# An adapter, attention and feed-forward block on one core: the split of maxima moved ahead of a staging copy, first value products halved, and the work ahead of the first scores re-ordered

### Which function is being tuned?

```python
# layer 0: an adapter whose weights depend on the condition (a hyper network)
dWd = ((h_lang @ Wdd.T + bdd) * DELTA_SCALE).reshape(B, BN, D)
dWu = ((h_lang @ Wdu.T + bdu) * DELTA_SCALE).reshape(B, D, BN)
down = relu(einsum('bld,bnd->bln', x, Wd + dWd) + bd)
x = x + einsum('bln,bdn->bld', down, Wu + dWu) + bu
# layer 1: 16 heads of 8; _ada_rmsnorm(x) = gamma * x * rsqrt(mean(x * x) + eps) + beta
h = _ada_rmsnorm(x, t, attn_gamma_w, attn_beta_w)
q, k, v = split(h @ W_q.T), split(h @ W_k.T), split(h @ W_v.T)
attn = softmax(scale * einsum('bnqd,bnkd->bnqk', q, k), axis=-1)
x = x + a_alpha * (einsum('bnqk,bnkd->bnqd', attn, v) merged @ W_o.T)
...
# then a gated feed-forward layer, a quantised one, and a layer norm
```

### What was edited?

- GpSimd: from group 1 on, the split of pair 2g+2 stands between the staging of tile 2 and that of tile 3; the split of pair 2g+3 stays behind the latter.
- The value products of tile 0 of a group are issued in two halves of 256 columns, as those of the other tiles already are.
- Ahead of the first scores: the four pieces of the second hyper product follow each other (they had the condition columns and x transposes before the last); down product and rectifier work in halves; the transposes of the normalised rows wait row tile by row tile and go to two banks, whose evacuation is shared by VectorE and ScalarE; several small steps change places or banks; the last lay-out of pair 1 and the value products of batch 0 come behind the first two score products.

```diff
@@ -102,8 +102,9 @@
         OT_BANK = bank[6]
         WO_BANK = ((bank[1], bank[2], bank[0], bank[3]), (bank[1], bank[2], bank[3], bank[4]))
         def l0_bank(b, t):
-            return bank[3 if b else t // 2]
-
+            return (bank[t // 2], bank[(3, 7)[t // 2]])[b]
+
+        L0_HALVES = ((bank[4], bank[6]), (bank[4], bank[5]))
         QT_BANK = [bank[1 + n % 2] for n in range(B * NT - 1)] + [bank[0]]
 
         ident = sb("ident", [P, P])
@@ -414,9 +415,9 @@
                 pool.wait_ge(S["m_hi"], pair + 1)
                 pool.tensor_tensor(part[:, :, 1, :], mx, part[:, :, 0, :], ALU.subtract).then_inc(S["m_split"], 1)
 
-            def stage_values(g, first=False):
-                for kc in range(NT):
-                    if not first:
+            def stage_values(g, kcs=range(NT)):
+                for kc in kcs:
+                    if g:
                         pool.wait_ge(S["pv_done"], 4 * g - 3 + kc)
                     pool.tensor_copy(Vst[:, kc, :, 0:DH + 1], Vaug[:, g, kc, :, :]).then_inc(S["v_staged"], 1)
 
@@ -438,14 +439,16 @@
             split_max(1)
             split_second(0)
             pool.wait_ge(S["v_evac"], 1)
-            stage_values(0, first=True)
+            stage_values(0)
             split_second(1)
             split_max(2)
             split_max(3)
             for g in range(1, G):
-                stage_values(g)
+                stage_values(g, range(NT - 1))
                 if g < G - 1:
                     split_max(2 * g + 2)
+                stage_values(g, (NT - 1,))
+                if g < G - 1:
                     split_max(2 * g + 3)
                 if g == 4:
                     pool.wait_ge(S["ld_rows"], 16 * 4)
@@ -509,16 +512,16 @@
             def transpose_small(half):
                 pe.wait_ge(S[f"ld_ws{half}"], 16 * 4)
                 if half:
-                    pe.wait_ge(S["wb_ready"], 2 * B)
+                    pe.wait_ge(S["qkvo_evac"], 4)
                 for n in range(4):
-                    last = pe.transpose(bank[(7, 3)[half]][0:C, n * P:(n + 1) * P], small_w[:, 4 * half + n, :], ident[:, :])
+                    last = pe.transpose(bank[(7, 6)[half]][0:C, n * P:(n + 1) * P], small_w[:, 4 * half + n, :], ident[:, :])
                 last.then_inc(S["ws_tr"], 1)
 
 
             def condition_columns(half):
                 pe.wait_ge(S["ws_evac"], half + 1)
                 for n in range(4 * half, min(4 * half + 4, N_COLS)):
-                    last = pe.matmul(bank[(7, 1)[half]][:, n * B:(n + 1) * B], small_wT[:, n, :], condT[0:C, :],
+                    last = pe.matmul(bank[(7, 6)[half]][:, n * B:(n + 1) * B], small_wT[:, n, :], condT[0:C, :],
                                      start=True, stop=True)
                 last.then_inc(S["cols_mm"], 1)
 
@@ -564,44 +567,45 @@
             def l0_down(b):
                 pe.wait_ge(S["wb_ready"], B)
                 pe.wait_ge(S["x_evac"], b + 1)
-                pe.matmul(bank[4 + b], wbT[:, 0, b, :], xT[:, b, :], start=True, stop=True).then_inc(S["down_mm"], 1)
-
-            def l0_up(b):
+                for half in range(2):
+                    at, end = L // 2 * half, L // 2 * (half + 1)
+                    pe.matmul(L0_HALVES[b][half][:, 0:L // 2], wbT[:, 0, b, :], xT[:, b, at:end], start=True, stop=True
+                              ).then_inc(S["down_mm"], 1)
+
+            def l0_up(b, half):
                 pe.wait_ge(S["wb_ready"], 2 * B)
-                pe.wait_ge(S["down_relu"], b + 1)
-                if b:
-                    pe.wait_ge(S["ws_evac"], 2)
-                for t in range(NT):
+                pe.wait_ge(S["down_relu"], 2 * b + half + 1)
+                for t in (2 * half, 2 * half + 1):
                     last = pe.matmul(l0_bank(b, t)[:, t * D:(t + 1) * D], downT[:, b, t * P:(t + 1) * P], wbT[:, 1, b, :],
                                      start=True, stop=True)
-                    if t % 2:
-                        last.then_inc(S["up_mm"], 1)
+                last.then_inc(S["up_mm"], 1)
 
             def transpose_qkvo():
                 pe.wait_ge(S["ld_qkvo"], 16 * 4)
-                pe.wait_ge(S["l0_sum"], 1)
+                pe.wait_ge(S["down_relu"], 2)
                 for n in range(4):
                     last = pe.transpose(bank[6][:, n * P:(n + 1) * P], qkvo[:, n, :], ident[:, :])
                 last.then_inc(S["qkvo_tr"], 1)
 
-            for k in range(PIECES):
-                hyper_product(0, k)
+            hyper_product(0, 0)
+            hyper_product(0, 1)
+            transpose_small(0)
+            hyper_product(0, 2)
+            hyper_product(0, 3)
             transpose_l0()
             hyper_transpose(0)
-            transpose_small(0)
-            hyper_product(1, 0)
-            hyper_product(1, 1)
-            hyper_product(1, 2)
+            for k in range(PIECES):
+                hyper_product(1, k)
+            transpose_x(0)
+            hyper_transpose(1)
+            pe.wait_ge(S["l0_sum"], 1)
+            l0_down(0)
+            l0_up(0, 0)
+            l0_up(0, 1)
+            transpose_x(1)
+            transpose_qkvo()
             condition_columns(0)
-            transpose_x(0)
-            hyper_product(1, 3)
-            l0_down(0)
-            hyper_transpose(1)
-            transpose_x(1)
-            l0_up(0)
-            transpose_qkvo()
             l0_down(1)
-            transpose_small(1)
 
             def feed_forward_weights(f):
                 if f == 0:
@@ -638,8 +642,10 @@
 
 
             def norm_transpose(stage, b, to):
-                pe.wait_ge(S["xn_done"], NT * (B * stage + b + 1))
                 for t in range(NT):
+                    if stage == 0 and t == NT // 2:
+                        to = bank[3]
+                    pe.wait_ge(S["xn_done"], NT * (B * stage + b) + t + 1)
                     last = pe.transpose(to[:, t * P:(t + 1) * P], xnorm[:, b, t, :], ident[:, :])
                 last.then_inc(S["norm_tr"], 1)
 
...
@@ -664,6 +670,8 @@
             def value_products(b):
                 if b:
                     ring_free(pe, ("values",))
+                else:
+                    pe.wait_ge(S["cols_ready"], 2)
                 to = ring_bank(("values",)) if b else bank[6]
                 for t in range(NT):
                     last = pe.matmul(to[:, t * D:(t + 1) * D], hT[:, b, t * P:(t + 1) * P], qkvoT[:, 2, :],
@@ -672,38 +680,37 @@
 
             def lay_out(pair, o):
                 first = pair == 0
-                if first and o == 0:
-                    pe.wait_ge(S["x1_done"], NT * B)
+                if first:
                     pe.wait_ge(S["choose_ready"], 2 * len(TERMS))
+                    pe.wait_ge(S["ff_evac"], 1)
                 if not first:
                     ring_free(pe, ("x", pair, o))
-                to = bank[2 + o] if first else ring_bank(("x", pair, o))
+                to = bank[(2, 0)[o]] if first else ring_bank(("x", pair, o))
                 for i, of in enumerate((S["qk_hi"], S["qk_lo"])):
                     pe.wait_ge(of, o + 1)
                     last = pe.matmul(to, choose[:, o, i, pair, :], parts[:, o, i, :], start=i == 0, stop=i == 1)
                 last.then_inc(S["first_mm" if first else "ring_filled"], 1)
 
             norm_transpose(0, 0, bank[2])
-            feed_forward_weights(0)
-            l0_up(1)
             for o in range(2):
                 queries_or_keys(0, o)
-            condition_columns(1)
-            value_products(0)
+            feed_forward_weights(0)
+            transpose_small(1)
             lay_out(0, 0)
+            l0_up(1, 0)
             lay_out(0, 1)
+            l0_up(1, 1)
             lay_out(1, 0)
-            lay_out(1, 1)
 
 
             def scores_for_max(n):
                 if n >= 2:
                     pe.wait_ge(S["s_maxed"], n - 1)
                 elif n == 0:
-                    pe.wait_ge(S["ff_evac"], 1)
-                    pe.wait_ge(S["cols_ready"], 2)
                     pe.wait_ge(S["q_first"], 1)
                     pe.wait_ge(S["k_first"], 1)
+                elif n == 1:
+                    pe.wait_ge(S["x1_done"], NT * B)
                 pair, t = divmod(n, NT)
                 if t == 0 and 0 < pair < LAID:
                     pe.wait_ge(S["ring_done"], TURN["x", pair, 1] + 1)
@@ -758,7 +765,7 @@
                 at, end = (0, L) if half is None else (L // 2 * half, L // 2 * (half + 1))
                 for j in range(GH):
                     mm = pe.matmul(OT_BANK[VW * j:VW * (j + 1), at:end], Vst[:, c, j, :], probs[:, c % 2, j, at:end],
-                                   start=c == 0, stop=c == NT - 1, tile_position=(0, VW * j), skip_group_check=True)
+                                   start=c == 0 and half != 1, stop=c == NT - 1, tile_position=(0, VW * j), skip_group_check=True)
                 if half != 0:
                     mm.then_inc(S["pv_done"], 1)
 
@@ -791,13 +798,12 @@
```

(79 more changed lines are left out.)

### What did one profiled run look like?

How to read it: one execution, slowest core, us unless ns; L and a number is a source line. 1 busy time by engine, 2 the same in 40 slices (tenths; PEclk the granted TensorE clock), 3 DMA queues, 4 the chain that set the end, 5 groups by cost and what they waited for, 6 DMA issues and landing times.

```text
span 202.2 us, 3779 instructions
## 1 busy us (share of the span) xinstructions
PE 177.0 (88%) x1269; PEld 88.8 (44%) x1269; DVE 148.1 (73%) x273; ACT 134.0 (66%) x299; POOL 56.6 (28%) x153
## 2 busy tenths in 40 slices
PE   0589979699999998989989898999999999999950
PEld 0257656244343333433433333363536664844530
DVE  2767465997668998787887899649946733399995
ACT  2011575979779676877877788768564465779891
POOL 8996100086210101111013111105500213001663
PEclk9999999999999999999999999999999999999985
DMA  4999615995996000000000000000000000000002
GB/s 145 350 393 333 162 60 160 293 223 157 294 244 146 0 3 5 1 1 6 2 2 4 1 2 6 2 6 0 0 3 2 0 0 0 0 0 3 0 2 105
DMA packets 7821, 15.74 MB, mean 78 GB/s; under 512 B 1210, under 2 KB 3194, under 8 KB 7546
## 3 DMA queue, kind: packets, MB, share of 16 engines
q1 hardware_dynamic: 7546, 15.37, 25.5%
q0 software_dynamic: 256, 0.13, 0.3%
HBM read 10.68 MB, written 4.72 MB: 76 GB/s over the span
## 4 chain that ended last, share of the span: by engine, by line
PE 62%; DVE 14%; issue 11%; ACT 5%; DMA 4%; POOL 2%; SPq 1%; DVEq 0%; POOLq 0%; ACTq 0%
PE bank L760 12%; PE bank L730 11%; PE bank L988 7%; PE bank L841 6%; PE bank L718 5%; DVE maxes L1478 5%; DMA hyper<-in_L_cond_Wdd 4%; PE bank L541 3%; PE bank L962 3%; PE bank L741 2%; PE bank L812 2%; PE bank L643 1%; ACT spare L1110 1%; PE bank L745 1%; POOL Vst L421 1%
## 5 line engine op out<-in xcount | busy, mean ns | idle before, releaser
L1478 DVE TENSOR_REDUCE maxes<-bank 128x2 f32<-128x1024 f32 x64 | 76.6, 1223 | 15.0 <-PE bank L718 14.9
L1255 ACT ACTIVATE probs<-bank 128x512 f32<-128x512 f32 x128 | 68.1, 601 | 12.7 <-PE bank L730 9.8
L730 PE MATMUL bank<-Qst,Kst 64*128 64x512 f32 x128 | 43.7, 462 | 0.5 <-ACT probs L1255 0.5
L718 PE MATMUL bank<-Kst,Qst 64*128 64x512 f32 x128 | 38.2, 447 | 2.5 <-DVE maxes L1478 2.5
L760 PE MATMUL bank<-probs,Vst 128*32 128x256 f32 (+1 forms) x400 | 37.9, 451 | 0.0
L730 PEld LDWEIGHTS bank<-Qst,Kst 64*128 64x128 f32 x128 | 18.8, 184 | 24.9 <-ACT probs L1255 14.7
L718 PEld LDWEIGHTS bank<-Kst,Qst 64*128 64x128 f32 x128 | 16.0, 184 | 8.8 <-DVE maxes L1478 7.6
L421 POOL COPY Vst<-spare 128x36 f32<-128x36 f32 x32 | 6.6, 219 | 42.5 <-PE bank L760 42.5
L413 POOL CAST max_split<-maxes 128x8 fp32r<-128x8 f32 x16 | 3.0, 189 | 50.5 <-DVE maxes L1478 50.5
L988 PE MATMUL bank<-up_T,hT 128*128 128x512 f32 x32 | 14.9, 599 | 0.0
L841 PE MATMUL bank<-hT,gate_hiddenT 128*128 128x512 f32 x32 | 14.9, 599 | 0.0
(11 more groups left out here) (202 smaller groups left out, 270.2 us busy)
## 6 DMA issues: line engine op xcount, KB each, us to landing
hyper<-in_L_cond_Wdd SPq DMA_DIRECT2D x4, 512.0 KB, 6.0
hyper<-in_L_cond_Wdu SPq DMA_DIRECT2D x4, 512.0 KB, 8.5
kept_rows<-Qst SPq DMA_DIRECT2D x8, 256.0 KB, 3.8
kept_rows<-hyper SPq DMA_DIRECT2D x8, 256.0 KB, 3.2
Qst<-kept_rows SPq DMA_DIRECT2D x2, 512.0 KB, 7.6
Kst<-kept_rows SPq DMA_DIRECT2D x2, 512.0 KB, 8.8
Qst<-kept_rows SPq DMA_DIRECT2D x2, 320.0 KB, 5.2
Kst<-kept_rows SPq DMA_DIRECT2D x2, 320.0 KB, 6.0
```

Source lines behind the costliest of these rows:

```text
L718: mm = pe.matmul(S_BUF[n % 2][:, i * L:(i + 1) * L], Qst[at:at + SEP, pair, t * P:(t + 1) * P], Kst[at:at + SEP, pair, :], start=True, sto ...
L730: pe.matmul(ring_bank(key), Kst[at:at + SEP, pair, c * P:(c + 1) * P], Qst[at:at + SEP, pair, :], start=True, stop=True).then_inc(S["ring_ ...
L1255: act.activation(probs[:, c % 2, j, :], ring_bank(("e", g, c, j)), ACT.Exp, scale=ATTN_SCALE).then_inc(S["ring_done"], 1)
L1478: dve.tensor_reduce(maxes[:, pair % 2, :, t], S_BUF[n % 2][:, :].rearrange("p (q k) -> p q k", k=L), AX_X, ALU.max).then_inc(S["s_maxed"], 1)
```

### What were the times without the change?

| quantity | value |
|---|---|
| device time, median (lowest to highest) | 203.96 us (203.7 to 205.87) |
| profiled execution: its own time, its span | 204.0 us, 202.2 us |
| busy share: TensorE, VectorE, ScalarE, GpSimd | 88%, 73%, 66%, 28% |
| first of the `scores_for_max` products | starts at 34.94 us |
| TensorE busy from 75 to 140 us | 60.32 of 65 us |
| granted TensorE clock over the span | 0.984 of full speed |

### Faster or slower?

The edit saved 1.0% of the run time.

The changed kernel takes 201.99 us (201.97 to 202.15) against 204.06 us before (the forecast started from 203.96): ratio 0.9895, 95% interval 0.9864 to 0.9926, so 2.1 us faster, where 198.8 us (196.8 to 201.2) was forecast. The profiled execution has a span of 200.1 us against 202.2.

A forecast was written before the change was run, and what follows sets the result against it. The prediction took TensorE to set the pace in the attention. From 203.96 us it subtracted 3.2 us for five group boundaries and 2.0 us for the head, giving 198.8 us, range 196.8 to 201.2.

The forecast's parts named there:

- the forecast's 5.2 us: Whole predicted gain: 3.2 us at five changes of head group in the attention, 2.0 us ahead of the first scores.
- With the split ahead of that staging, the transpose needs no wait: Group boundaries in the attention: GpSimd splitting before its last staging removes TensorE's idle 0.87 us before transposing the split maxima.
- The first half product waits only 0.2 us for the copy: Group boundaries: first half value product waits for VectorE's old-group copy, ending 103.53 us, some 0.2 us after TensorE is ready.
- The halving itself I price at zero: Group boundaries: issuing the first value products in two halves was itself taken to change the time by zero.
- 0.65 us of each boundary's 0.87: Group boundaries: of the idle 0.87 us, 0.65 us kept for each of five groups, 3.2 us in all.
- Head: 2.0 us: Stretch ahead of the first scores: the re-ordering was claimed to gain 2.0 us.
- The first link: Head: with all four pieces together, the second hyper product's last piece starts near 18.5 us, about 1.6 us earlier.
- 0.5 for the halves: Head: halved down products and rectifiers, each half starting its up products, add some 0.5 us of gain.
- The finer waits of the normalised rows and the shared evacuation: Head: their possible gain was claimed mostly spent on TensorE's queue, where columns and second down product now stand ahead.
- its way to a slower end: Head and boundaries: added waits and early value products starve VectorE by 2 us, halving costs more; near 205 us, slower 0.02.

### Why was the prediction wrong, point by point?

**The main cause.** The change does two things to each boundary between two groups of heads in the attention, and they work against each other. Moving GpSimd's split of the maxima ahead of its last staging copy removes a wait of 0.87 us, in which TensorE stood for those maxima, from each of five boundaries, and shortens these five groups by 4.7 us: with only this edit on the kernel before they took 56.84 us instead of 61.54. Halving the first value products gives 2.6 us of that back. The first half now comes after the second tile's scores instead of the whole after the fourth's, and there TensorE waits for VectorE's copy of the old group's result out of the same bank. With the products whole again, and all else as changed, the kernel took 199.06 us against 201.99, and the five groups 56.83 us against 59.46. With the copy cut to half its columns it took 199.67 us. The third part of the change, the re-ordered head (all ahead of the first scores), took 203.94 us against 204.08 when it stood alone: nothing clear of the measurement. Of the forecast's 5.2 us, 1.1 are missing at the boundaries and 1.9 at the head.

**"With the split ahead of that staging, the transpose needs no wait": right, and a little small.** The split now runs 2.2 us ahead of its transpose. The forecast counted at most 0.87 us for each group; measured were 0.94 (4.7 / 5). What the other 0.07 are is open.

**The first half product waits only 0.2 us for the copy: a step that failed.** The mechanism was named, its size was not: the five waits sum to 2.9 us, 0.6 each. The forecast took the copy's end from the trace of before (103.53 us), and set against it, without a working, that TensorE would be ready 0.2 us earlier, so near 103.3. In the trace of before TensorE was free at 102.24 us (it idled 0.87 until 103.11). In the trace of after it is ready for the half product 0.94 us after it begins the transpose (101.70 to 102.64, the start at 103.20 less an idle 0.56), and the product starts 0.14 us behind the copy's end (103.06). On the rows of before that makes ready near 103.2 and started near 103.7: a wait of some 0.5 us. The copy waits in VectorE's queue behind reductions whose scores TensorE made before the boundary, so it does not move up when TensorE's wait for GpSimd goes.

**"The halving itself I price at zero": wrong as a price of the edit.** It cost 2.9 us in time (199.06 to 201.99 us), because of where it puts the first half. The forecast kept 0.65 us of each boundary's 0.87; measured, the split gives 0.94 and the halving leaves 0.42 of it.

The second half is issued without a start flag.
**"Head: 2.0 us": the other step that failed.** It measured 0.1 us. The first link held: the last hyper product ends 1.6 us earlier (19.86 for 21.50). Then it leaks away link by link.
- Only 1.1 us reach the residual of batch 0 (23.78 for 24.86 us), where the forecast added 0.5 for the halves. The down product now stands behind the transposes of the second hyper product. Before, its rectifier (22.59 to 23.28 us) was over while VectorE still had to finish the second weight (at 23.99); now that weight is done at 22.36, the rectifier's halves run from 22.37 to 23.22, and the up products wait 0.28 us for the first. This is by the traces, and no run isolates this link.
- Only 0.1 us reach the squares that the normalisation starts with (25.08 for 25.18): ScalarE has to evacuate batch 1's x transposes first, and these now stand behind the up products in TensorE's queue. With the transposes as early as before, the kernel took 200.88 us, 1.1 less. This was not in the forecast, which looked at TensorE's order and not at what it does to ScalarE's.
- The finer waits of the normalised rows and the shared evacuation did give something, against the forecast: the queries' products start at 28.84 us for 29.80. But only 0.35 us are left at the first scores (34.59 for 34.94) and the first reduction (35.13 for 35.48). Batch 1's up products now stand between the two lay-outs in TensorE's queue, and batch 1's residual ahead of the keys' evacuation in VectorE's, which starts at 33.70 us for 34.04; by the traces alone.
- Then the value products of batch 0, moved ahead of the third scores and held there by the condition columns, take those 0.35 us and more: the third reduction starts 0.3 us later than before. With those products behind the fourth scores the kernel took 201.2 us, 0.8 less. The forecast named this, as part of its way to a slower end, and priced it at nothing in the sum.

The two repairs together would give the head back some 1.9 us (1.1 + 0.8, an estimate; no run has both).

**What the forecast left out.** The waits row tile by row tile stand in a helper, the transposes of the normalised rows, that later stages use as well. From the copy of the seventh group to the end of the span the two traces without the new head have 63.48 and 63.47 us, those of the changed kernel and of the new head alone 63.16 and 63.13: 0.3 us gained far behind the stretch that was re-ordered. The first such transposes behind the attention start 8.60 us after that copy, for 9.20 before (136.94 to 145.54, 138.72 to 147.92). This rests on traces alone; no run changed only that helper.

**The sum that was measured**: +0.3 us up to the first group's copy (63.75 to 64.05; the trace of the new head alone has 63.72, so the difference between two executions can be all of it), -4.7 for the split, +2.6 for the halving, -0.3 behind the attention: -2.1 us, as measured. The terms are read from the traces.

### What carries over to other kernels?

When a wait is removed, look up which event comes next for the same engine, and reckon both sides of that meeting anew from the boundary: one that hangs on a third engine's queue does not move up with the removed wait. Issuing part of a product earlier is only free if all that it waits for is earlier too, the copy out of its bank above all. And when one engine's queue is re-ordered, follow each moved instruction to the engine that consumes it: what stands in that engine's queue behind it is held up by it.

### What did the runs show of the hardware?

In one execution of the kernel before with nothing but the split moved, the granted clock of TensorE was 0.50 of full speed (1.2 of 2.4 GHz) from 41 to 44 us, and 16 small products there took 1.85 us that took 1.04 in the kernel before:

```profile
40.80 1.85 PE L743 MATMUL bank<-ident,max_split 128*2 128x128 f32 x16 [0.23 <-POOL max_split L415]
```

In the kernel before TensorE was about as busy ahead of it (1.10 us of the two from 39 to 41, against 1.14; from 34 to 41 us its longest idle stretch was 1.08 us in both traces) and kept full speed (us, busy time of TensorE, its weight loads, VectorE, ScalarE and GpSimd, granted clock, DMA):

```profile
39.00:41.00 2.00, 1.10 (x7) 0.46 (x8) 2.00 (x3) 1.85 (x5) 0.60 (x3) 1.00 0.84 234
41.00:44.00 3.00, 3.00 (x28) 1.79 (x27) 2.96 (x4) 1.93 (x4) 3.00 (x2) 1.00 1.05 246
```

The Trainium skill, TensorE: Matmul & The Clock Gate, section Part 1: The HAM clock gate, says that TensorE's clock has these two levels and falls to the lower after too little activity; the level agrees with the trace (0.50). Why one of two executions with nearly the same load fell and the other did not is not shown by anything in these traces. The first group's copy came about 1.2 us late with it, a quarter of the 4.7 us under study: a single trace may carry such a fall, so compare stretch by stretch, between marks that both kernels have.
